# A packed table word per tile, and unguarded tiles up to the 64th, in a mixture-of-experts stage

## The chip, the cores and the metric

The kernel runs on one core of one Trainium2 chip. The metric is the device time of one execution in microseconds (us). Beside the timed runs there is one profiled execution, from which all rows here are taken.

## The reference, cut to what matters

Two layers are applied to an activation `x` of 4 x 512 tokens with 512 channels. Each layer runs a gated mixing over time and then a feed-forward part that is added to `x`. The feed-forward of layer 0 is a quantised dense one; that of layer 1 is a mixture of experts, and the change is in it:

```python
w, sel = _routing(x, gate_w)                      # top 4 of 32 experts per token, weights normalised
cw_large = zeros((T, 32)).at[rows, sel].add(w)
cw_small = zeros((T, 16)).at[rows, sel // 2].add(w)
large = _moe(x, Wg, Wu, Wd, cw_large)             # 512 -> 192 -> 512 per expert
small = _moe(x, cWg, cWu, cWd, cw_small)          # 512 -> 128 -> 512 per pair of experts
return large + 0.05 * small
# _moe: a = silu(x @ Wg[e]) * (x @ Wu[e]) * cw[:, e];  sum over e of a @ Wd[e]
```

## The kernel before

The program has four stages: `setup`, `mix` (the mixing of both layers), `bitnet_route` (layer 0's feed-forward and the routing of layer 1) and `experts`. The routing sorts the 2048 x 4 = 8192 choices of (token, expert) into lists per expert, and the lists into tiles of 128 rows; an expert with n choices gets n/128 tiles, rounded up, and at least one. So there are at least 64 tiles and at most `LISTED` = 96. With the data used here 80 tiles are worked on (the added rows go out in 80 indirect transfers).

At the end of `bitnet_route` VectorE (DVE) works out a table with one row per tile: `tile_expert` (which expert), `tile_col` (which column of the list), `tile_next` (the expert whose weights are to be prepared now, which is the expert after next, or 0 for none) and `tile_first` (does an expert begin). TensorE (PE) transposes its four columns into one partition (L843), and DVE copies them out (L1230). `tile_end` is the number of tiles, made even.

In `experts` each engine runs its own loop over the tiles, and only semaphores tie the loops together. In step t:

- **PE** turns the rows of tile t+1 (L1477, `ps_rows_T`), makes the gate product of tile t with the transposition of the hidden values of tile t-1 in its middle (`ps_e_gate`, L1513), the up product of t (`ps_e_up`) and the down product of t-1 (`ps_e_out`). Every float32 product is made of three: high by high, low by high, high by low (L1486 to L1488), with the operands split into a high and a low part.
- **ScalarE (ACT)** makes the high parts: of the turned rows (L1557), of the hidden values (L1566), then the silu (L1570), then high parts of weights (`prepare_high`, L1551), then copies the result out of PSUM (L1580).
- **DVE** makes the low parts in this order: the row weight and the rows of t+1 (L1610, L1612), the hidden values of t-1 (L1620, L1622), the hidden values of t themselves (L1628, L1630, which needs the up product), then low parts of weights (`prepare_low`, L1599 and L1601).
- **GpSimd (POOL)** gathers the rows of a tile five tiles ahead and adds the result of tile t to the output in an indirect transfer (L1438).
- **SyncE (SP)** streams the weights of the experts in, three experts deep, waiting for the low parts that free a stage.

The weights of an expert are prepared in three parts, each at its own tile: the gate part when a tile's own `tile_next` asks for it, the up part one tile later, the down part two tiles later. So after its own work ACT and DVE each ask three times per step, every time with a load from the table:

```python
def called_for(eng, t, prepare, part):            # part of t, of t-1 and of t-2
    n = look(eng, S["tile_next"], t, 0, E - 1)    # look: a value_load from SBUF into a register, L1312
    with eng.If(n > 0):                           # L1337
        prepare(n, part, t)
```

A fourth load on DVE, of `tile_expert`, picks the column of the row weight. PE loads `tile_expert` twice per step, POOL loads three values.

`steps` runs tile 0 to 3 as straight code, tiles 4 to 31 in a loop of four tiles per turn (L1321), and tiles from 32 to 95 in a second loop (L1324) in which every pair of tiles stands under an `If` on the tile count (L1326). After the loops the last tile's down product is made. POOL's loop is built in the same way.

Of the kernel before, what the change touches and what calls it, by code (L numbers as in the profile page):

```python
# [19 lines left out]
F32 = mybir.dt.float32  # L20
# [23 lines left out]
E = 32  # L44
K = 4
# [3 lines left out]
SMALL_SCALE = 0.05  # L49
LISTED = TOKENS * K // P + E  # L50
JT = TOKENS // P

# [3 lines left out]
def done(n):  # L56
    return n + LEAD
# [510 lines left out]
def bitnet_route(nc, A, S):  # L568

    with ExitStack() as ctx:
        def sb(name, shape, dt):
            return ctx.enter_context(nc.sbuf_tensor(name, shape, dt))
# [24 lines left out]
        ps_y = ps("ps_down", [P, 512], F32)  # L598
# [4 lines left out]
        ps_tab = ps_gate[0]  # L603
# [39 lines left out]
        before = sb("before", [P, 2, E], F32)  # L643
# [18 lines left out]
        passed_n = hp[:, 1, 5*E:6*E]  # L662
        tab = sb("tile_table", [P, 4], F32)
        start = sb("tile_start", [P, 1], F32)
# [29 lines left out]
        tabled = sem("r_tabled")  # L694
# [51 lines left out]
        def _(pe):  # L746
# [248 lines left out]
        def _(dve):  # L995
# [220 lines left out]
            then(v.tensor_tensor(valid[:], valid[:], first[:], ALU.mult))  # L1216
            v.scalar_tensor_tensor(out=tab[:, 2:3], in0=tab[:, 0:1], scalar=2.0, in1=valid[:], op0=ALU.add, op1=ALU.mult).then_inc(tabled, 1)

# [9 lines left out]
            dve.wait_ge(tab_turned, 1)  # L1228
            for k, name in enumerate(("tile_expert", "tile_col", "tile_next", "tile_first")):
                v.tensor_copy(S[name][:], ps_tab[0:1, k * P:(k + 1) * P])  # L1230

def experts(nc, A, S):
# [7 lines left out]
    with ExitStack() as ctx:  # L1241
# [165 lines left out]
        def _(pool):  # L1407
# [33 lines left out]

            end = look(pool, S["tile_end"], 0, E, LISTED)
            pool.wait_ge(S["x_stored"], 16 * (TILES + 1))
# [7 lines left out]
            with pool.Fori(1, E // XS - 1) as four:  # L1451
# [3 lines left out]
            with pool.Fori(E // XS - 1, LISTED // XS) as four:  # L1455
                for n in range(0, XS, 2):
                    with pool.If(end > four * XS + n + XS):
                        for par in range(2):
                            gather(four * XS + n + par + XS + 1, (n + par + 1) % XS)
                    with pool.If(end > four * XS + n):  # L1460
                        for par in range(2):
                            add(four, n + par)
            for n in range(XS):
                pool.wait_ge(gathered[n], 16 * (E // XS + (n < 1)))
            for n in range(XS):
# [76 lines left out]
        def _(act):  # L1542
# [16 lines left out]
            def step(four, n, t=None, nxt=True, prev=True, mid=True):  # L1559
                t, par = four * XS + n if t is None else t, n % 2  # L1560
                if nxt:
                    rows_high(t + 1, 1 - par)
                if prev:
                    act.wait_ge(a_turned, done(t))
                    act.wait_ge(down_done, done(t - 2))
                    nc.scalar.activation(ah[:, 1 - par, :], ps_a[:], ACT.Copy).then_inc(ah_done, 1)  # L1566
                if mid:
                    act.wait_ge(gate_done, done(t + 1))
                    act.wait_ge(a_done, done(t - 1))
                    nc.scalar.activation(sg[:, par, :], ps_g[par][:], ACT.Silu).then_inc(silu_done, 1)  # L1570
                    called_for(act, t, prepare_high, GATE)
                    if prev:
                        called_for(act, t - 1, prepare_high, UP)
                    if not isinstance(t, int) or t > 1:
                        called_for(act, t - 2, prepare_high, DOWN)
                if prev:
                    act.wait_ge(down_done, done(t))

                    act.wait_ge(added[(n - 1) % XS], (four + (n - 1) // XS) * 16 + 16)
                    nc.scalar.activation(y[:, (n - 1) % XS, :], ps_y[1 - par][:], ACT.Copy).then_inc(y_done, 1)  # L1580

# [9 lines left out]
        def _(dve):  # L1591
# [12 lines left out]

            def rows_low(four, n):
                t, par = four * XS + n, n % 2
                e = look(dve, S["tile_expert"], t, 0, E - 1)
                dve.wait_ge(a_done, done(t - 1))
                dve.wait_ge(gathered[n % XS], (four + n // XS) * 16 + 16)
                nc.vector.tensor_copy(weight[:, par:par + 1], x[:, n % XS, bass.ds(C + e, 1)])  # L1610
                dve.wait_ge(xh_done, done(t + 1))
                nc.vector.tensor_tensor(xl[:, par, :], ps_x[:], xh[:, par, :].bitcast(F32), ALU.subtract).then_inc(xl_done, 1)  # L1612

            def step(four, n, t=None, nxt=True, prev=True, mid=True):
                t, par = four * XS + n if t is None else t, n % 2
                if nxt:
                    rows_low(four, n + 1)
                if prev:
# [4 lines left out]
                if mid:  # L1623
# [9 lines left out]
                                                   op0=ALU.mult, op1=ALU.mult).then_inc(a_done, 1)  # L1633
                    called_for(dve, t, prepare_low, GATE)
                    if prev:
                        called_for(dve, t - 1, prepare_low, UP)
                    if not isinstance(t, int) or t > 1:
                        called_for(dve, t - 2, prepare_low, DOWN)

# [8 lines left out]
def program(nc, A, out):  # L1648
    with ExitStack() as ctx:
# [26 lines left out]
        assert LISTED + 1 <= P  # L1676
        for name in ("tile_expert", "tile_col", "tile_next", "tile_first"):
            keep(ctx, name, [1, P], I32)
# [45 lines left out]
```

## Time and profile before

| what | us |
|---|---|
| median of 3 runs (lowest, highest) | 1125.05 (1124.84, 1125.29) |
| profiled execution, its own time | 1123.7 |
| its span from first to last instruction | 1122.0 |
| PE busy in it | 934.3 (83%) |
| DVE busy / ACT busy / POOL busy | 767.9 / 690.7 / 628.0 |
| mean granted PE clock, share of full | 0.956 |

Register, branch and semaphore instructions don't count as busy: an engine that does only those is shown as idle until "issue". In the chain of waits they appear with a q behind the engine's name. The ends of matmuls are modelled, so steps are measured from start to start.

### The profile page before, as it was taken

The numbers are of one execution on the slowest core, as the hardware profiler recorded it, in microseconds if no ns is written. First come the engines' busy times: TensorE is split into PE (matmuls) and PEld (weight loads), VectorE is DVE, ScalarE is ACT, GpSimd is POOL, SyncE is SP. The second block draws the span as 40 slices with busy tenths as digits, with TensorE's granted clock in tenths as the row PEclk, the third lists the DMA queues.
The fourth block names the chain that finished last, engine by engine and source line by source line (L and its number), as shares of the span: only waits on it lengthen the run. The fifth ranks groups of instructions, "written<-read, shape, count | busy, mean of one in ns | idle before, by whom it ended". The sixth has DMA issues, their size and how long they took to land.

```text
span 1122.0 us, 27070 instructions
## 1 busy us (share of the span) xinstructions
PE 934.3 (83%) x5991; PEld 763.4 (68%) x6017; DVE 767.9 (68%) x1597; ACT 690.7 (62%) x1196; POOL 628.0 (56%) x660
## 2 busy tenths in 40 slices
PE   4988788928999999841999999998998979998893
PEld 4988688914455555431888788887887868787683
DVE  6999799828899999963634746455556376555741
ACT  4988688958888888732634646454555365455631
POOL 3789799825477777754354445444444534444431
PEclk9999899969999999965999999999999999999997
DMA  6354423040111101118965775859576568767542
GB/s 207 134 192 149 161 87 142 31 169 11 39 39 38 39 30 39 39 39 223 286 139 128 181 174 113 218 121 232 117 179 175 120 165 222 183 151 197 118 63 28
DMA packets 107492, 143.51 MB, mean 128 GB/s; under 512 B 14848, under 2 KB 64896, under 8 KB 107296
## 3 DMA queue, kind: packets, MB, share of 16 engines
q1 hardware_dynamic: 87248, 98.88, 28.0%
q0 software_dynamic: 20176, 43.84, 20.6%
q8 instruction: 29, 0.48, 0.2%
q14 instruction: 39, 0.32, 0.1%
HBM read 112.22 MB, written 30.46 MB: 127 GB/s over the span
## 4 chain that ended last, share of the span: by engine, by line
PE 41%; issue 6%; DVEq 2%; DVE 2%; SPq 1%; DMA 1%; ACT 1%; ACTq 0%; POOL 0%; POOLq 0%
PE ps_e_gate L1486 4%; PE ps_rows_T L1477 4%; PE ps_e_gate L1488 4%; PE ps_e_gate L1487 4%; PE ps_e_out L1486 4%; PE ps_e_up L1486 4%; PE ps_e_up L1487 4%; PE ps_e_up L1488 4%; PE ps_e_out L1488 3%; PE ps_e_out L1487 3%; PE ps_hidden_T L1513 2%; PE ps_e_out L1490 2%; PE ps_e_out L1491 1%; DVEq L1312 1%; DMA e_stage_down<-in_L_ffn_Wd 1%
## 5 line engine op out<-in xcount | busy, mean ns | idle before, releaser
L1438 POOL DMA_INDIRECT out<-s_x,e_target x80 | 132.0, 1649 | 226.6 <-issue 160.0
L1422 POOL DMA_INDIRECT s_x<-rows,e_index x81 | 92.2, 1138 | 74.9 <-POOL e_index L1419 70.9
L1580 ACT ACTIVATE s_x<-ps_e_out 128x512 f32<-128x512 f32 x80 | 47.3, 591 | 114.5 <-PE ps_e_out L1491 113.5
L1486 PE MATMUL ps_e_gate<-e_gate_up_high,e_rows_T_high 128*128 x320 | 113.6, 355 | 0.0
L973 POOL DMA_INDIRECT lists<-token_of,place x64 | 78.2, 1222 | 49.8 <-DVE place L1108 34.1
L960 POOL TENSOR_TENSOR hidden_ln<-hidden,s_ln 128x512 f32<-128x512 f32 x64 | 83.6, 1318 | 39.9 <-DVE hidden L1040 24.3
L1599 DVE TENSOR_TENSOR e_gate_up_low<-e_stage_gate_up,e_gate_up_high (+1 forms) x64 | 61.4, 960 | 58.6 <-ACT e_gate_up_high L1551 34.9
L1488 PE MATMUL ps_e_gate<-e_gate_up_high,e_rows_T_low 128*128 x320 | 99.6, 311 | 0.0
L1487 PE MATMUL ps_e_gate<-e_gate_up_low,e_rows_T_high 128*128 x320 | 99.6, 311 | 0.0
L1486 PE MATMUL ps_e_up<-e_gate_up_high,e_rows_T_high 128*128 x320 | 99.4, 311 | 0.0
L1487 PE MATMUL ps_e_up<-e_gate_up_low,e_rows_T_high 128*128 x320 | 99.1, 310 | 0.0
L1488 PE MATMUL ps_e_up<-e_gate_up_high,e_rows_T_low 128*128 x320 | 99.0, 309 | 0.0
L1551 ACT ACTIVATE e_gate_up_high<-e_stage_gate_up (+1 forms) x64 | 54.0, 844 | 70.2 <-SPq L1389 37.5
L1477 PE MATMUL ps_rows_T<-s_ident,s_x 128*128 128x128 f32 x324 | 52.8, 286 | 51.0 <-issue 24.6
L1477 PEld LDWEIGHTS ps_rows_T<-s_ident,s_x 128*128 128x128 f32 x324 | 35.6, 142 | 80.9 <-issue 56.6
L1486 PE MATMUL ps_e_out<-e_down_high,e_hidden_T_high 128*128 x160 | 68.1, 425 | 26.2 <-issue 18.8
L332 PE MATMUL ps_den<-s_ident,forward 128*128 128x128 f32 x256 | 53.6, 292 | 35.4 <-DVE backward L519 18.6
L1610 DVE COPY e_row_weight<-s_x 128x1 f32 x81 | 12.2, 151 | 102.7 <-issue 102.6
L1628 DVE SCALAR_TENSOR_TENSOR e_hidden<-ps_e_up,e_row_weight,e_silu 128x256 f32<-128x256 f32 x80 | 38.7, 484 | 54.3 <-PE ps_e_up L1488 29.9
L787 PE MATMUL ps_gate<-s_wT,f_quant_T 128*128 128x512 bf16 x241 | 66.1, 391 | 3.5 <-ACT f_quant_T L865 2.7
L792 PE MATMUL ps_up<-s_wT,f_quant_T 128*128 128x512 bf16 x255 | 67.5, 387 | 0.1
L332 PEld LDWEIGHTS ps_den<-s_ident,forward 128*128 128x128 f32 x256 | 40.3, 198 | 39.5 <-issue 28.4
(217 smaller groups left out, 3124.8 us busy)
## 6 DMA issues: line engine op xcount, KB each, us to landing
e_stage_gate_up<-in_L_ffn_Wg SPq DMA_DIRECT2D x32, 384.0 KB, 6.3
e_stage_gate_up<-in_L_ffn_Wu SPq DMA_DIRECT2D x32, 384.0 KB, 7.4
s_x<-in_gate_T SPq DMA_DIRECT2D x16, 512.0 KB, 5.2
s_x<-in_up_T SPq DMA_DIRECT2D x16, 512.0 KB, 5.0
s_x<-in_down_T SPq DMA_DIRECT2D x16, 512.0 KB, 4.8
e_stage_down<-in_L_ffn_Wd SPq DMA_DIRECT2D x32, 256.0 KB, 5.1
e_stage_down<-in_L_ffn_Wd SPq DMA_DIRECT2D x64, 128.0 KB, 5.7
key<-in_side_T SPq DMA_DIRECT2D x16, 256.0 KB, 5.2
```

The source lines that it names most:

```text
L332: nc.tensor.matmul(out[:, here], fwd[q][l][:, here], S["ident"][:], start=True, stop=False)
L787: last = nc.tensor.matmul(ps_gate[n % 2][:], qT[:, par, k, :], S["wT"][0][:, k, n * 512:(n + 1) * 512], start=(k == 0), stop=(k == CT - 1))
L792: last = nc.tensor.matmul(ps_up[n % 2][:], qT[:, par, k, :], S["wT"][1][:, k, n * 512:(n + 1) * 512], start=(k == 0), stop=(k == CT - 1))
L960: nc.gpsimd.tensor_tensor(hp[:, par, n * 512:(n + 1) * 512], h[:, n % 2, :], S["ln"][:, n * 512:(n + 1) * 512], ALU.mult).then_inc(hp_done, 1)
L973: nc.gpsimd.indirect_dma_start(S["lists"], bass.IndirectOffsetOnAxis(place[par][:, k:k + 1], 0), token[par][:], None, bounds_check=P * 512 ...
L1422: nc.gpsimd.indirect_dma_start(x[:, n, :], None, S["rows"], bass.IndirectOffsetOnAxis(idx[:, n:n + 1], 0), bounds_check=TOKENS + P - 1).th ...
L1438: nc.gpsimd.indirect_dma_start(S["out"], bass.IndirectOffsetOnAxis(to[:, n:n + 1], 0), y[:, n, :], None, bounds_check=TOKENS + P - 1, oob_ ...
L1477: last = nc.tensor.transpose(ps_x[:, k * P:(k + 1) * P], x[:, n % XS, k * P:(k + 1) * P], S["ident"][:])
L1486: nc.tensor.matmul(out, lhs_hi[:, at], rhs_hi(k), start=(k == 0), stop=False)
L1487: nc.tensor.matmul(out, lhs_hi[:, at], rhs_lo(k), start=False, stop=False)
L1488: last = nc.tensor.matmul(out, lhs_lo[:, at], rhs_hi(k), start=False, stop=(k == parts - 1 and stacked is None))
L1599: last = nc.vector.tensor_tensor(lo, src, hi.bitcast(F32), ALU.subtract)
```

## The change

Three things are changed, all of them for the `experts` stage.

First, the third table row becomes a packed word: `tile_next` of tile t in bits 0 to 4, of t-1 in bits 5 to 9, of t-2 in bits 10 to 14, and the expert of tile t+1 in bits 15 to 19. DVE scales three columns of the table for it, and PE adds up four shifted products in the place of one transposition. ACT and DVE load the word once per step; `called_for` takes a field of it by division and remainder on the register.

Second, the order on DVE: `rows_low` makes the low part of the rows first, then loads the word, takes the expert from it, and copies the row weight last, with the semaphore that told of the low rows now on the copy. ACT loads the word ahead of the silu.

Third, tiles up to the 64th run without an `If` (there are always 64), and the loop with `If`s begins at the 65th, on PE, ACT, DVE and POOL. The last step on ACT picks its output buffer by a register.

```diff
+FULL = TOKENS * K // P
...
-            for k in range(4):
-                last = nc.tensor.transpose(ps_tab[0:1, k * P:(k + 1) * P], tab[:, k:k + 1], S["ident"][:])
-            last.then_inc(tab_turned, 1)
+            for k in (0, 1, 3):
+                nc.tensor.transpose(ps_tab[0:1, k * P:(k + 1) * P], tab[:, k:k + 1], S["ident"][:])
+            word = ps_tab[0:1, 2 * P:3 * P]
+            nc.tensor.matmul(word, tab[:, 2:3], S["ident"][:], start=True, stop=False)
+            nc.tensor.matmul(word[:, 1:P], tab[:, 4:5], S["ident"][:, 0:P - 1], start=False, stop=False)
...
-            end = look(eng, S["tile_end"], 0, E, LISTED)
+            end = look(eng, S["tile_end"], 0, FULL, LISTED)
...
-            with eng.Fori(1, E // XS) as four:
+            with eng.Fori(1, FULL // XS) as four:
                 for n in range(XS):
                     step(four, n)
-            with eng.Fori(E // XS, LISTED // XS) as four:
+            with eng.Fori(FULL // XS, LISTED // XS) as four:
...
-        def called_for(eng, t, prepare, part):
-
-            n = look(eng, S["tile_next"], t, 0, E - 1)
+        def word_of(eng, t):
+
+            return look(eng, S["tile_word"], t, 0, E ** 4 - 1)
+
+        def called_for(eng, word, t, prepare, part):
+
+            n = (word // E ** part) % E
             with eng.If(n > 0):
                 prepare(n, part, t)
+
+        def expert_after(word):
+
+            return word // E ** 3
...
                 if mid:
+                    word = word_of(act, t)
                     act.wait_ge(gate_done, done(t + 1))
...
-                e = look(dve, S["tile_expert"], t, 0, E - 1)
+                dve.wait_ge(xh_done, done(t + 1))
+                nc.vector.tensor_tensor(xl[:, par, :], ps_x[:], xh[:, par, :].bitcast(F32), ALU.subtract)
+                word = None if before is None else word_of(dve, before)
+                e = 0 if before is None else expert_after(word)
                 dve.wait_ge(a_done, done(t - 1))
                 dve.wait_ge(gathered[n % XS], (four + n // XS) * 16 + 16)
-                nc.vector.tensor_copy(weight[:, par:par + 1], x[:, n % XS, bass.ds(C + e, 1)])
-                dve.wait_ge(xh_done, done(t + 1))
-                nc.vector.tensor_tensor(xl[:, par, :], ps_x[:], xh[:, par, :].bitcast(F32), ALU.subtract).then_inc(xl_done, 1)
+                nc.vector.tensor_copy(weight[:, par:par + 1], x[:, n % XS, bass.ds(C + e, 1)]).then_inc(xl_done, 1)
+                return word
...
-                    called_for(dve, t, prepare_low, GATE)
-                    if prev:
-                        called_for(dve, t - 1, prepare_low, UP)
-                    if not isinstance(t, int) or t > 1:
-                        called_for(dve, t - 2, prepare_low, DOWN)
+                    for part in (GATE, UP, DOWN):
+                        called_for(dve, word, t - part if not isinstance(t, int) or t >= part else 0, prepare_low, part)
```

## Rows read from the trace of the kernel before

**Rows 1.** Busy time by stretch: us busy (x instructions) per engine, clock, DMA share, GB/s.

```profile
700.00:750.00 50.00, 48.26 (x294) 42.41 (x293) 24.84 (x56) 23.11 (x43) 23.39 (x31) 1.00 0.70 163
```

**Rows 2.** Timeline of PE: where step 1 and step 79 begin (start, length).

```profile
536.79 0.63 PE L1477 MATMUL ps_rows_T<-s_ident,s_x 128*128 128x128 f32 x4 [0.93 <-DVE e_rows_T_low L1612]
...
1094.31 0.65 PE L1477 MATMUL ps_rows_T<-s_ident,s_x 128*128 128x128 f32 x4 [0.25 <-issue]
```

**Rows 3.** Timeline of PE: a step without delay.

```profile
571.36 0.39 PE L1491 MATMUL ps_e_out<-e_down_low,e_hidden_T_high 128*128 x1
571.59 0.60 PE L1477 MATMUL ps_rows_T<-s_ident,s_x 128*128 128x128 f32 x4
...
575.88 0.39 PE L1486 MATMUL ps_e_out<-e_down_high,e_hidden_T_high 128*128 x1
...
577.86 0.32 PE L1477 MATMUL ps_rows_T<-s_ident,s_x 128*128 128x128 f32 x1
```

**Rows 4.** Timeline of PE: a step with both delays.

```profile
775.05 0.31 PE L1488 MATMUL ps_e_up<-e_gate_up_high,e_rows_T_low 128*128 x1
776.42 0.49 PE L1486 MATMUL ps_e_out<-e_down_high,e_hidden_T_high 128*128 x1 [1.06 <-issue]
...
779.40 0.43 PE L1477 MATMUL ps_rows_T<-s_ident,s_x 128*128 128x128 f32 x2 [0.85 <-issue]
```

**Rows 5.** Waits from 520 us on: us in total, times, longest.

```profile
ACT s_x L1580 <- PE ps_e_out L1491: 113.5, 47, 5.6
DVE e_row_weight L1610 <- issue: 102.6, 53, 4.1
...
PE ps_e_out L1486 <- issue: 18.8, 22, 3.0
```

**Rows 6.** Timeline of DVE: a step that prepares a down part.

```profile
769.40 0.49 DVE L1628 SCALAR_TENSOR_TENSOR e_hidden<-ps_e_up,e_row_weight,e_silu 128x256 f32<-128x256 f32 x1 [1.48 <-PE ps_e_up L1488]
...
772.96 0.69 DVE L1601 SCALAR_TENSOR_TENSOR e_down_low<-e_stage_small_down,e_down_high  x1 [2.81 <-issue]
...
775.88 0.29 DVE L1622 TENSOR_TENSOR e_hidden_T_high<-ps_hidden_T,e_hidden_T_high 64x128 fp32r<-64x128 f32 x1
```

**Rows 7.** Timeline of DVE: a step that prepares nothing.

```profile
671.82 0.48 DVE L1628 SCALAR_TENSOR_TENSOR e_hidden<-ps_e_up,e_row_weight,e_silu 128x256 f32<-128x256 f32 x1 [1.29 <-PE ps_e_up L1488]
...
675.60 0.15 DVE L1610 COPY e_row_weight<-s_x 128x1 f32 x1 [3.04 <-issue]
...
676.74 0.29 DVE L1622 TENSOR_TENSOR e_hidden_T_high<-ps_hidden_T,e_hidden_T_high 64x128 fp32r<-64x128 f32 x1
```

**Rows 8.** Line 1312 (the look): ns min/median/max, first and last start.

```profile
L1312 DVEq FUSED_REGOPS  x481: 53/190/218, 527.1 to 1101.1; - x161
...
L1312 DVEq TENSOR_LOAD <-s_tile_next x237: 298/309/1155, 536.3 to 1100.8; - x119
...
L1312 PEldq TENSOR_LOAD <-s_tile_expert x160: 296/304/1182, 526.5 to 1103.5; - x160
```

**Rows 9.** Branches, by line: ns min/median/max.

```profile
L1337 DVEq COMPARE_BRANCH  x237: 43/56/74, 536.9 to 1101.4; - x119
...
L1326 PEldq COMPARE_BRANCH  x32: 67/71/210, 746.3 to 1102.9; - x32
```

**Rows 10.** Groups by line from 520 us on: busy us, mean ns.

```profile
L1599 DVE TENSOR_TENSOR e_gate_up_low<-e_stage_gate_up,e_gate_up_high (+1 forms) x64 | 61.4, 960 | 58.6 <-ACT e_gate_up_high L1551 34.9 <-issue 23.5
```

**Rows 11.** Chain of waits at the end: start, us.

```profile
1098.92 0.09 DVE e_hidden L1628
...
1105.96 0.42 DVE e_hidden_T_low L1620
```

**Rows 12.** Timeline where the routing ends.

```profile
505.96 0.27 DVE L1230 CAST s_tile_first<-ps_gate 1x128 int32<-1x128 f32 x1
...
508.42 0.32 SPq L738 DMA_DIRECT2D s_list<-lists  x1
```

**Rows 13.** Timeline of PE: the longest delay of the stage.

```profile
924.09 0.79 PE L1486 MATMUL ps_e_out<-e_down_high,e_hidden_T_high 128*128 x1 [3.00 <-issue]
```

More of the change, by code:

```diff
@@ L841, in _ @@
             pe.wait_ge(tabled, 1)
-            for k in range(4):
-                last = nc.tensor.transpose(ps_tab[0:1, k * P:(k + 1) * P], tab[:, k:k + 1], S["ident"][:])
-            last.then_inc(tab_turned, 1)
+            for k in (0, 1, 3):
[3 more added lines that the diff above has]
+            nc.tensor.matmul(word[:, 1:P], tab[:, 4:5], S["ident"][:, 0:P - 1], start=False, stop=False)
+            nc.tensor.matmul(word[:, 2:P], tab[:, 5:6], S["ident"][:, 0:P - 2], start=False, stop=False)
+            nc.tensor.matmul(word[:, 0:P - 1], tab[:, 6:7], S["ident"][:, 1:P], start=False, stop=True).then_inc(tab_turned, 1)
         @block.scalar
@@ L1228, in _ @@
             dve.wait_ge(tab_turned, 1)
-            for k, name in enumerate(("tile_expert", "tile_col", "tile_next", "tile_first")):
+            for k, name in enumerate(("tile_expert", "tile_col", "tile_word", "tile_first")):
                 v.tensor_copy(S[name][:], ps_tab[0:1, k * P:(k + 1) * P])
@@ L1440, in add @@
                                              compute_op=ALU.add).then_inc(added[n], 16)
-            end = look(pool, S["tile_end"], 0, E, LISTED)
+            end = look(pool, S["tile_end"], 0, FULL, LISTED)
             pool.wait_ge(S["x_stored"], 16 * (TILES + 1))
@@ L1450, in _ @@
                 add(0, n)
-            with pool.Fori(1, E // XS - 1) as four:
+            with pool.Fori(1, FULL // XS - 1) as four:
                 for n in range(XS):
@@ L1454, in _ @@
                     add(four, n)
-            with pool.Fori(E // XS - 1, LISTED // XS) as four:
+            with pool.Fori(FULL // XS - 1, LISTED // XS) as four:
                 for n in range(0, XS, 2):
@@ L1570, in step @@
                     nc.scalar.activation(sg[:, par, :], ps_g[par][:], ACT.Silu).then_inc(silu_done, 1)
-                    called_for(act, t, prepare_high, GATE)
-                    if prev:
-                        called_for(act, t - 1, prepare_high, UP)
-                    if not isinstance(t, int) or t > 1:
-                        called_for(act, t - 2, prepare_high, DOWN)
+                    for part in (GATE, UP, DOWN):
+                        called_for(act, word, t - part if not isinstance(t, int) or t >= part else 0, prepare_high, part)
                 if prev:
                     act.wait_ge(down_done, done(t))
-                    act.wait_ge(added[(n - 1) % XS], (four + (n - 1) // XS) * 16 + 16)
-                    nc.scalar.activation(y[:, (n - 1) % XS, :], ps_y[1 - par][:], ACT.Copy).then_inc(y_done, 1)
+                    if mid:
+                        act.wait_ge(added[(n - 1) % XS], (four + (n - 1) // XS) * 16 + 16)
+                        to_row = y[:, (n - 1) % XS, :]
+                    else:
+                        act.wait_ge(added[1], four * 16 + 16)
+                        act.wait_ge(added[3], four * 16)
+                        to_row = y[:, bass.ds((t + XS - 1) % XS, 1), :].rearrange("p a c -> p (a c)")
+                    nc.scalar.activation(to_row, ps_y[1 - par][:], ACT.Copy).then_inc(y_done, 1)
             for part in (GATE, UP, DOWN):
@@ L1616, in step @@
                 if nxt:
-                    rows_low(four, n + 1)
+                    word = rows_low(four, n + 1, before=t)
                 if prev:
@@ L1633, in step @@
                                                    op0=ALU.mult, op1=ALU.mult).then_inc(a_done, 1)
-                    called_for(dve, t, prepare_low, GATE)
-                    if prev:
-                        called_for(dve, t - 1, prepare_low, UP)
-                    if not isinstance(t, int) or t > 1:
-                        called_for(dve, t - 2, prepare_low, DOWN)
+                    for part in (GATE, UP, DOWN):
+                        called_for(dve, word, t - part if not isinstance(t, int) or t >= part else 0, prepare_low, part)
             for part in (GATE, UP, DOWN):
@@ L1676, in program @@
         assert LISTED + 1 <= P
-        for name in ("tile_expert", "tile_col", "tile_next", "tile_first"):
+        for name in ("tile_expert", "tile_col", "tile_word", "tile_first"):
             keep(ctx, name, [1, P], I32)
```

11 lines of the change are left out of this document (7 added, 4 removed).

## The prediction

> **What bounds the kernel now.** I read the windows first. In the experts stage PE is busy 48 of 50 us at full clock [rows 1], which looks like a stage bound by PE. But the ends of matmuls are modelled, so I went to the timeline of PE and measured from start to start. A step without delay takes 577.86 - 571.59 = 6.27 us, 0.34 of it from the last down matmul to the next transposition; where that edge is shortest it is 0.23 (571.36 to 571.59), so the floor is 6.16 [rows 3]. Steps 1 to 78 take 1094.31 - 536.79 = 557.5 us [rows 2]; at the floor they would take 78 x 6.16 = 480.5. So 77 us are lost, and the timeline puts them in two places, of which rows 4 show one step. Ahead of the down product PE waits: 775.05 to 776.42 is 1.37 where 0.15 is the pace. Summed over the 78 steps this excess is 29.7 us. At the edge between steps, over 0.23 each, it is 36.1 us. Some 11 us are left in groups that run slower after a wait.
>
> Who makes PE wait ahead of the down product? It needs the low half of the hidden values from DVE. In the step of rows 6 DVE finishes it at 775.88 + 0.29 = 776.17, and PE starts 0.25 later [rows 4]. So the chain on DVE, from the hidden values of one tile to the low half of them, took 776.17 - 769.40 = 6.77 us, where about 6.16 - 0.25 - 0.1 = 5.8 are to be had. Of that, 2.81 is idle, "issue": DVE's sequencer working through three table loads and three branches ahead of the first preparation [rows 6]. The same idle time stands before the row weight, 102.6 us in all [rows 5]. A step that prepares nothing takes 676.74 + 0.29 - 671.82 = 5.21, just short enough, and 3.78 of it goes by until the row weight, with four loads [rows 7]. So DVE's sequencer, with VectorE itself half idle [rows 1], sets PE's pace wherever weights are prepared.
>
> The edge I put down to PE's own sequencer: between the last down matmul and the transposition it makes two table loads of 304 ns [rows 8] with their checks, about 1.9 us (estimate from that row and the gaps in the chain of waits), and it can begin only when the down product has been let go. So a late DVE causes most of this loss too.
>
> **The change part by part.** *Loads on DVE.* One asking costs (3.78 - 0.14) / 4 = 0.91 us in rows 7, of which the load is 0.309 and the check 0.19 [rows 8], the branch 0.056 [rows 9]. What replaces it is a division and remainder on a register and the same branch. No row shows this split; the nearest is the register work of that line, 53 to 218 ns [rows 8]. With the branch and the gaps (0.2 to 0.3) it comes to 0.3 to 0.55; I take 0.4, since powers of two are simple, so three askings fall from 2.73 to 1.2: 1.5 us less per step, bounds 1.1 to 1.8. The fourth load moves behind the low rows and partly runs beside them (0.69 us for the rows), which may give 0.5 more where DVE is busy preparing.
>
> *What this makes of the chain.* A gate or up part is 0.96 + 0.69 less overlap, 1.57 [rows 10]; a down part 1.9 [rows 6]. Counting parts in DVE's timeline, of 80 steps 23 prepare nothing, 18 one gate or up part, 12 a down part, 9 two gate or up parts, 12 one of each and 6 all three. Today their chains are 5.2, 5.9, 6.8, 6.9, 7.5 and 8.4 us against 5.8. After: the light ones fall to 4.9 (they then hang on PE's own transposition of the hidden values in mid gate), the double ones to 5.4 and 5.7 (0.84 hidden values + parts + 1.4 for rows, weight and low halves), and all three to 7.25, since 0.84 + 5.0 + 1.4 is DVE's own work. So 6 steps still delay PE by 1.4, that is 8.4 us. The worst stretch, with PE 3.00 idle at 924.09 [rows 13], waits in the chain for weights that SP may only load when DVE has freed a stage: 3.5 stay there, and 2 in the first steps. Delay ahead of the down product: 29.7 - 14 = 15.7 gained.
>
> *The edge.* With the low half ready at 4.9 the sequencer lets the down product go, needs 0.8 to issue it and 1.9 for its loads: 7.6 against the 8.0 (a step of 6.16 and a down product of some 1.87) at which PE finishes. So light steps lose about 0.1, double ones 0.5, triple ones 1.3: 53 x 0.1 + 21 x 0.5 + 6 x 1.3 = 23.6, against 36.1: 12.5 gained. The slower groups go from 11 to about 7: 4 gained.
>
> *`If`s.* 16 are removed on each engine. Their price on PE is 71 ns with some 0.15 of gaps [rows 9], or 2 to 4 us if all of it lay at the edge; it is inside the 12.5. The Trainium skill (Advanced Engine Details and Errata, Control Flow Timing) puts a compare-and-branch at about 108 ns; by that the 16 would be worth 1.7 us.
>
> *The end.* DVE takes 1105.96 - 1098.92 = 7.0 us from the last hidden values to their low half [rows 11], in three askings and the passing of 4 empty turns of the loop, which stay: 1.5 gained.
>
> *The table.* Three matmuls and three small DVE operations more, under 1.5 us, but DVE is done at 506.2 and SP goes on at 508.42, when the scattered lists have landed [rows 12]: nothing, and up to 1.5 lost if those landed early.
>
> *ACT* loses two loads of three; it waits 113.5 us for PE's down product [rows 5], so that gains nothing by itself, but its high parts come earlier and DVE doesn't wait for them. *POOL* loses its `If`s; it gathers five tiles ahead, so nothing waits for that: nothing. The row weight now comes after the low rows, and with it the signal on which PE's gate product, the next turn and POOL's gather wait. PE needs it some 3 us later; if that cover were gone, each step would pay the look, 0.7.
>
> *Sum.* 15.7 + 12.5 + 4 + 1.5 = 33.7 us. From the profiled 1123.7 that gives 1090.0; the median stands 1.35 above it: **1091 us**.
>
> **The rivals.**
>
> *A, PE keeps its edges.* If they come from PE's own loads, which don't change and take up to 1182 ns [rows 8], only 15.7 + 4 + 1.5 = 21 are gained: 1104. For it: edges stand also after steps without any wait (0.34 in rows 3). Against: they are larger after a wait (rows 4).
>
> *B, more is hidden.* If the double steps hide wholly, and the edges but for the triple ones, 26 of the 77 are left: 49.5 with the end's 1.5 less 1 for the table: 1076.
>
> *C, the weight stream takes over.* SP works its queue in order. If staging is late by 0.5 us more for each of 30 experts, 15 come off the gain: 1106. Rows 13 speak for it, but only one stretch is as bad.
>
 By that rule the time would stay; the trace shows DVE idle while the loads run.
>
> *E, slower.* The look now stands on DVE between the low rows and the low half. If its load is as long as the longest (1155 ns, rows 8) in most steps, and no overlap comes, the low half of a light step comes at 4.9 + 0.85 + 0.5 = 6.25, 0.45 late, and the edge another 0.9 late: 53 steps x 1.35 = 72 lost against the 34 and the 5 that they lose now, or 1125 + 33 = 1158. It decides once the look costs 1 us in more than half of the steps; the median load says it doesn't.
>
> **How the numbers follow.** The forecast 0.58, A 0.17, B 0.10, C 0.09, D 0.03, E 0.03. The likeliest one's own range is 1083 to 1100, from the bounds of the split (1.1 to 1.8 per step). Taking in A and most of C above and half of B below gives 1077 to 1107. Faster by over 0.2%, which is about what a measurement of this kernel can tell from none (2.3 us): 0.94. Within: 0.03. Slower: 0.03.
>
> **What would show it.** Right: DVE's idle time before the row weight falls from 102.6 to under 60; PE's step in light stretches is 6.2 to 6.4; the excess ahead of the down product stays only in steps with three parts; the tail of DVE is 5.5. Wrong: edges as large as before (A); DVE waiting for high parts or ACT for staging (C); the low half of light steps later than 5.2 after the hidden values (E). The forecast fails if the split on registers costs as much as a load.

## The result, and the profile after

| | before | after |
|---|---|---|
| median (lowest, highest), us | 1125.04 (1124.84, 1125.29) | 1079.56 (1078.70, 1080.77) |
| profiled execution / its span, us | 1123.7 / 1122.0 | 1080.13 / 1078.4 |
| mean granted PE clock, share of full | 0.956 | 0.954 |

The ratio is 0.9596, 95% interval 0.9580 to 0.9613: 45.5 us faster. The forecast was 1091; the time lies inside the stated range (1077 to 1107), but 11.4 below the forecast and below the range of the forecast's own mechanism (1083 to 1100). It is nearer to rival B (1076).

The timeline of PE in the changed kernel, where step 1 and step 79 begin, and the first matmul of two steps between which nothing is late (start, length), answers to [rows 2, 3]:

```profile
536.10 0.52 PE L1493 MATMUL ps_rows_T<-s_ident,s_x 128*128 128x128 f32 x3 [2.41 <-DVE e_row_weight L1633]
...
569.24 0.62 PE L1493 MATMUL ps_rows_T<-s_ident,s_x 128*128 128x128 f32 x4
...
575.43 0.60 PE L1493 MATMUL ps_rows_T<-s_ident,s_x 128*128 128x128 f32 x4
...
633.27 0.65 PE L1493 MATMUL ps_rows_T<-s_ident,s_x 128*128 128x128 f32 x4 [0.58 <-issue]
...
1050.61 0.39 PE L1507 MATMUL ps_e_out<-e_down_low,e_hidden_T_high 128*128 x1
1051.02 0.43 PE L1493 MATMUL ps_rows_T<-s_ident,s_x 128*128 128x128 f32 x2
```

Steps 1 to 78 take 514.9 us, where they took 557.5. A light step is 6.19, next to the floor of 6.16. The row at 633.27 is an edge that is left (an edge is the time from the last down matmul of a step to the first transposition of the next; sums of edges count what is over the shortest, 0.23): it stands where PE's loop makes a turn.

The waits of the changed kernel from 520 us on (us in total, times, longest) answer to [rows 5]:

```profile
ACT s_x L1600 <- PE ps_e_out L1507: 129.1, 69, 5.3
DVE e_rows_T_low L1628 <- ACT e_rows_T_high L1573: 67.2, 43, 2.9
...
DVE e_row_weight L1633 <- issue: 17.3, 49, 0.4
...
DVE e_down_low L1621 <- ACT e_down_high L1567: 10.9, 14, 1.2
PE ps_rows_T L1493 <- issue: 10.0, 23, 0.9
PE ps_e_out L1502 <- issue: 8.1, 5, 3.1
```

DVE's idle time ahead of the row weight is gone (102.6 to 17.3). It now stands ahead of the low rows, where DVE waits for ACT: DVE is early. PE's wait ahead of the down product is 8.1 in 5 steps, where it was 18.8 in 22.

DVE in a step of the changed kernel that prepares a gate and a down part answers to [rows 6]:

```profile
805.86 0.48 DVE L1650 SCALAR_TENSOR_TENSOR e_hidden<-ps_e_up,e_row_weight,e_silu 128x256 f32<-128x256 f32 x1 [1.35 <-issue]
...
806.51 0.95 DVE L1619 TENSOR_TENSOR e_gate_up_low<-e_stage_gate_up,e_gate_up_high  x1
807.38 0.68 DVE L1619 TENSOR_TENSOR e_gate_up_low<-e_stage_small_gate_up,e_gate_up_high  x1
807.98 0.68 DVE L1621 SCALAR_TENSOR_TENSOR e_down_low<-e_stage_small_down,e_down_high  x1
...
810.39 0.14 DVE L1633 COPY e_row_weight<-s_x 128x1 f32 x1
...
810.88 0.29 DVE L1644 TENSOR_TENSOR e_hidden_T_high<-ps_hidden_T,e_hidden_T_high 64x128 fp32r<-64x128 f32 x1
```

There is no idle time between the parts, and the low half is ready 810.88 + 0.29 - 805.86 = 5.31 us after the hidden values, with one part more than in [rows 6], where it took 6.77. What an asking now costs is in the lines of the branch and of the register work (ns min/median/max; they answer to [rows 8, 9]):

```profile
L1349 DVEq COMPARE_BRANCH  x240: 43/56/74, 535.8 to 1056.5; - x120
...
L1349 DVEq FUSED_REGOPS  x160: 127/132/151, 537.6 to 1056.3; - x160
```

132 ns of register work and 56 of branch, with gaps some 0.35 us; three take about 0.9 to 1.0 where they took 2.73. The one load that is left stands between the low rows and the row weight.

The end, from the chain of waits (start, us), answers to [rows 11]:

```profile
1057.19 0.23 PE ps_e_out L1507
1057.42 3.30 issue
1060.72 0.91 PE ps_hidden_T L1529 x3
1061.73 0.50 ACT e_hidden_T_high L1582
1062.25 0.43 DVE e_hidden_T_low L1642
```

Before, DVE came last here. Now PE's own sequencer passes the four empty turns of the loop (3.30 "issue") before it turns the last hidden values. DVE's sequencer is through its own empty turns at 1060.8, hardly earlier than PE's, and waits 1.4 us more for what comes from PE and ACT.

### The profile page after: what moved, and what is told of

Its sections match the earlier page's. It is cut to its first block, busy times and chain, and to the rows that moved or that the text cites. A ratio compares the mean times of both kernels' runs of the same rounds, so it can differ in the third digit from the quotient of the medians.

```text
span 1078.4 us, 25950 instructions
## 1 busy us (share of the span) xinstructions
PE 924.9 (86%) x6023; PEld 765.7 (71%) x6024; DVE 765.1 (71%) x1600; ACT 689.5 (64%) x1196; POOL 627.9 (58%) x660
## 4 chain that ended last, share of the span: by engine, by line
PE 42%; issue 3%; SPq 2%; DVE 1%; DVEq 1%; DMA 1%; ACT 1%; ACTq 1%; POOL 0%; POOLq 0%
PE ps_e_gate L1502 4%; PE ps_e_gate L1504 4%; PE ps_e_gate L1503 4%; PE ps_e_up L1502 4%; PE ps_e_up L1503 4%; PE ps_e_up L1504 4%; PE ps_rows_T L1493 4%; PE ps_e_out L1502 3%; PE ps_e_out L1504 3%; PE ps_e_out L1503 3%; PE ps_hidden_T L1529 2%; PE ps_e_out L1506 2%; PE ps_e_out L1507 2%; DMA e_stage_gate_up<-in_L_ffn_Wu 1%; DVE e_gate_up_low L1619 1%
## 5 line engine op out<-in xcount | busy, mean ns | idle before, releaser
L1628 DVE TENSOR_TENSOR e_rows_T_low<-ps_rows_T,e_rows_T_high 128x512 fp32r<-128x512 f32 x81 | 55.6, 687 | 67.2 <-ACT e_rows_T_high L1573 67.2
L1493 PE MATMUL ps_rows_T<-s_ident,s_x 128*128 128x128 f32 x324 | 52.2, 285 | 33.3 <-DMA s_x<-rows,e_index 18.8
L1502 PE MATMUL ps_e_out<-e_down_high,e_hidden_T_high 128*128 x160 | 64.6, 404 | 11.5 <-issue 8.1
L788 PE MATMUL ps_gate<-s_wT,f_quant_T 128*128 128x512 bf16 x256 | 68.4, 391 | 2.3 <-ACT f_quant_T L870 2.3
L1582 ACT ACTIVATE e_hidden_T_high<-ps_hidden_T 128x384 fp32r<-128x384 f32 x80 | 39.3, 492 | 45.8 <-PE ps_hidden_T L1529 45.7
```

What stands on the lines that cost most here:

```text
L788: last = nc.tensor.matmul(ps_gate[n % 2][:], qT[:, par, k, :], S["wT"][0][:, k, n * 512:(n + 1) * 512], start=(k == 0), stop=(k == CT - 1))
L1493: last = nc.tensor.transpose(ps_x[:, k * P:(k + 1) * P], x[:, n % XS, k * P:(k + 1) * P], S["ident"][:])
L1502: nc.tensor.matmul(out, lhs_hi[:, at], rhs_hi(k), start=(k == 0), stop=False)
```

## The experiments

An asking is one look for a part to prepare, with its branch. **Theory 1** is the prediction's: the time was lost in DVE's asking between two tiles, and PE's edges shrink because the low half comes earlier. **Theory 2**: the edges are the `If`s. **Theory 3**: loads hold each other up, whichever engine makes them. Each run is given with its ratio to runs of the kernel before on the same chip, with the 95% interval; those runs had medians of 1122 to 1124 us and went from 1119 to 1128. Where two versions are compared, it is by their ratios times 1125.

### The words alone

```diff
-            end = look(eng, S["tile_end"], 0, FULL, LISTED)
+            end = look(eng, S["tile_end"], 0, E, LISTED)
...
-            with eng.Fori(1, FULL // XS) as four:
+            with eng.Fori(1, E // XS) as four:
```

(and so in the other loops)

> The words alone: everything of the change but the range in which the loops branch on the tile count, which is from the 33rd tile again, on the four engines. Theory 1, DVE's asking: nearly the whole gain is the time that DVE's sequencer no longer spends between two tiles, so it stays: 1084 us, the 4 us lost being 16 If's of some 0.3 us on PE where they stand at the edge of a step. Theory 2, the If's: PE's edges fell by 10.5 us in steps 32 to 63, where the If's went, and by 3.8 in steps 1 to 31, where none went, so 6.7 us or more are the If's: 1087 to 1090. Theory 3, the loads hold each other up, whichever engine makes them: as theory 1 here, 1084.

Measured: 1083.85 us, ratio 0.9658 (0.9633 to 0.9684), 7 us above the changed kernel with an uncertainty of about 3. So the words make some 38 us of the gain. The size of the `If`s fits theory 2's number as well as theory 1's within that uncertainty; the next run narrows it.

### The branches alone

```diff
-            with eng.Fori(1, E // XS) as four:
+            with eng.Fori(1, FULL // XS) as four:
```

(in the kernel before; and so in the other loops)

> The range of the branches alone: the kernel before, with its four loads, and branches on the tile count only from the 65th tile. Theory 1: 16 If's of some 0.15 to 0.3 us each, 1120 to 1123 us. Theory 2: 1115 to 1118. Theory 3: 1120 to 1123.

Measured: 1117.88 us, ratio 0.9955 (0.9939 to 0.9971): 5.1 us for 16 `If`s, 0.3 each, with an interval of 1.8 us either way. By the ratio that is 1119.9 (1118.1 to 1121.7): at the edge of theory 1 (1120 to 1123), with theory 2 (1115 to 1118) just outside the interval. From the timeline of PE, the edges of steps 32 to 63 sum up to 17.2 before, 11.4 here and 6.7 in the changed kernel. How much of the first 5.8 is the `If`s is open to some 2 us: the edges of steps 2 to 31, whose code is the same in both, are 9.0 before and 11.4 here. In the changed kernel those, where no `If` stood, fell as well, to 3.7.

### The word on DVE only, ACT with three loads

```diff
-  called_for(act, word, t - part ...
+  called_for(act, word if part == GATE else word_of(act, t), t - part ...
```

> As the changed kernel, but ACT loads the word anew for each of its three parts, so that it makes three loads per tile, as before the change; DVE makes one. Theory 1: ACT has time to spare, 1079.6 to 1081 us. Theory 3: a third of the loads that went were ACT's, so a third of the gain at the least goes with them, 1092 us or more. If ACT's high parts come late for DVE, DVE's waits for the high parts grow and the time lies between.

Measured: 1099.05 us, ratio 0.9775 (0.9749 to 0.9800): 20 us slower than the changed kernel. Theory 1 as put has fallen: with DVE's asking short, ACT has no time to spare. The number is within theory 3, which the runs with ACT's word alone decide.

### ACT as it was before

```diff
-                    word = word_of(act, t)
...
-                        called_for(act, word, t - part ...
+                            nn = look(act, S["tile_next"], t - part, 0, E - 1)
+                            with act.If(nn > 0):
+                                prepare_high(nn, part, t - part)
```

> As the changed kernel, but ACT asks as before the change, with three loads from a table of its own that holds a number per tile and no division (one small operation more builds that table after the routing). Theory 1b, in two steps: with DVE's asking short, ACT's asking ahead of the high parts is what DVE waits for next, so ACT's loads cost here what they cost in the last run but for the division, 1094 to 1099 us. Rival: it was the division on top of the loads, which ACT did not have before, that made the last run slow: 1080 to 1086. Theory 1 as first put (ACT has time to spare): 1080.

Measured: 1101.65 us, ratio 0.9815 (0.9788 to 0.9842). It wasn't the division: without it the time is no shorter than in the run before, and above the 1094 to 1099 expected. (In the run before, one of ACT's three loads stood ahead of the silu; here all three stand behind it. That this makes the difference wasn't tried.) Here is ACT in a step with a gate and a down part, then DVE in the same step (timelines of this run):

```profile
815.50 0.84 ACT L1570 ACTIVATE e_gate_up_high<-e_stage_gate_up  x1 [0.61 <-SPq L1408]
816.26 0.62 ACT L1570 ACTIVATE e_gate_up_high<-e_stage_small_gate_up  x1
818.09 0.63 ACT L1570 ACTIVATE e_down_high<-e_stage_small_down  x1 [1.22 <-PE ps_e_out L1510]
```

```profile
816.27 0.48 DVE L1655 SCALAR_TENSOR_TENSOR e_hidden<-ps_e_up,e_row_weight,e_silu 128x256 f32<-128x256 f32 x1 [1.42 <-issue]
...
820.20 0.69 DVE L1626 SCALAR_TENSOR_TENSOR e_down_low<-e_stage_small_down,e_down_high  x1 [1.44 <-ACT e_down_high L1570]
...
823.14 0.30 DVE L1649 TENSOR_TENSOR e_hidden_T_high<-ps_hidden_T,e_hidden_T_high 64x128 fp32r<-64x128 f32 x1
```

ACT stands idle for 1.22 us ahead of the down part. The releaser named, PE's down product, came last by the clock, but ACT's sequencer got to that wait only after its loads, and then waited no time there (17 ns). The rows of its loads from 814.4 to 818 are

```profile
L1323 ACTq TENSOR_LOAD <-s_tile_next x3: 277/324/777, 814.5 to 816.5; - x3
```

The third load, of 777 ns where most take 0.3 us, begins at 816.53, and its check and branch end at 817.6. DVE then waits 1.44 for the high part, and its low half comes 823.14 + 0.30 - 816.27 = 7.17 after the hidden values, against 5.31 in the changed kernel. There ACT goes through without a gap:

```profile
804.56 0.85 ACT L1567 ACTIVATE e_gate_up_high<-e_stage_gate_up  x1
805.32 0.61 ACT L1567 ACTIVATE e_gate_up_high<-e_stage_small_gate_up  x1
805.84 0.62 ACT L1567 ACTIVATE e_down_high<-e_stage_small_down  x1
```

The waits of this run sum it up:

```profile
DVE e_down_low L1626 <- ACT e_down_high L1570: 32.8, 19, 2.6
...
DVE e_row_weight L1638 <- issue: 16.3, 47, 0.4
```

DVE's own idle time has gone as in the changed kernel (16.3), and the wait for ACT's high down parts is 32.8 where the changed kernel has 10.9. **Theory 1b**: DVE and ACT ask for the same work side by side, and the later of the two sets the low half.

### ACT's word alone

The kernel before with ACT's three loads made one word; DVE, the order and the `If`s as before.

```diff
+                    word = word_of(act, t)
...
-                    called_for(act, t, prepare_high, GATE)
+                    for part in (GATE, UP, DOWN):
+                        called_for(act, word, t - part ...
```

> The kernel before with ACT's word alone: ACT loads one word per tile in place of three numbers; DVE's four loads, its old order and the If's from the 33rd tile stay. If ACT's loads count only once DVE's asking is short, 1122 to 1126 us. If ACT's loads held DVE back in the kernel before too, 1105 to 1115.

Measured: 1121.68 us, ratio 0.9992 (0.9976 to 1.0008): nothing. Its waits:

```profile
DVE e_row_weight L1633 <- issue: 100.6, 53, 3.6
...
DVE e_down_low L1624 <- ACT e_down_high L1570: 1.4, 2, 1.1
```

It is the mirror image. DVE hardly waits for ACT any more (1.4; the kernel before had 23.0, 12 times), but its own asking is as long as ever.

### The word on ACT only, DVE with four loads

```diff
-  called_for(dve, word, t - part ...
+  called_for(dve, word_of(dve, t), t - part ...
```

> As the changed kernel, but DVE loads the word anew for each of its three parts, four loads per tile in all, as before the change, and splits each one too; ACT makes one. Theory 1: the gain is lost but for the If's and the place of the first load, 1112 to 1122 us. Theory 3: ACT's share of the gain stays, 1105 us or less.

Measured: 1119.82 us, ratio 0.9965 (0.9950 to 0.9980). With the `If`s gone as well it is no better than the branches alone (0.9955). DVE splits each of its words here too, which costs it a little more than before. So here too ACT's loads cost nothing by themselves, and with the last two runs theory 3 falls: ACT has as many loads fewer as in the changed kernel, and nothing else got faster by it.

The middle of DVE's chain, from the hidden values of a tile to the low half, by what the step prepares (median us, from the timeline of DVE in each run), shows why both are needed:

| prepares | before | ACT's word alone | DVE's word, ACT as before | both (changed) | forecast |
|---|---|---|---|---|---|
| nothing | 5.5 | 5.4 | 5.1 | 4.8 | 4.9 |
| a gate or up part | 6.1 | 6.0 | 4.9 | 4.8 | 4.9 |
| a down part | 6.7 | 6.7 | 6.2 | 4.9 | 4.9 |
| two gate or up parts | 6.6 | 6.9 | 5.7 | 5.1 | 5.4 |
| one of each | 7.1 | 7.2 | 6.8 | 5.8 | 5.7 |
| all three | 8.2 | 8.2 | 8.1 | 7.5 | 7.25 |

### The old order on DVE

```diff
+                word = None if before is None else word_of(dve, before)
+                e = 0 if before is None else expert_after(word)
...
                 dve.wait_ge(xh_done, done(t + 1))
                 nc.vector.tensor_tensor(xl[:, par, :], ps_x[:], ...
-                word = None if before is None else word_of(dve, before)
-                e = 0 if before is None else expert_after(word)
```

(the row weight moves ahead of the low rows with it)

> As the changed kernel, but with the old order on DVE: the load of the word and the row weight ahead of the low rows. If the new place of the load matters, the load of 0.75 us stands in the chain again wherever DVE comes late to the low rows: 7 us at the steps with three parts, 1086, up to 1095 if the steps with two parts lose their cover too. If DVE has idle time ahead of the low rows in all but the steps with three parts (it waits 67 us there for ACT's high rows) and the signal for the row weight is no later, 1080 to 1083.

Measured: 1078.57 us, ratio 0.9598 (0.9577 to 0.9620). The order is worth nothing that can be measured: the load only takes up time in which DVE would wait for ACT. Its waits:

```profile
DVE e_row_weight L1631 <- issue: 44.9, 45, 1.9
...
DVE e_hidden_T_low L1642 <- ACT e_hidden_T_high L1582: 22.8, 48, 5.5
...
DVE e_rows_T_low L1633 <- ACT e_rows_T_high L1573: 17.1, 32, 0.9
```

The three make 84.8 us. In the changed kernel the row weight and the rows make 17.3 + 67.2 = 84.5, and the low half of the hidden values 6.1 more.

### A third load on PE

```diff
+                if mid and prev:
+                    third = look(pe, S["tile_expert"], t, 0, E - 1)
```

> As the changed kernel, with a third load of the expert per step on PE, whose value nothing uses. If PE's sequencer has some 0.4 us to spare in a step, as the sum of the prediction has it (7.6 of 8.0), a load with its check of 0.9 us costs about 0.5 in each of 78 steps: 1119 us. If PE's loads are wholly hidden behind the matmuls in its queue, and the edges left have another cause: 1080 to 1083.

Measured: 1112.72 us, ratio 0.9906 (0.9883 to 0.9929), 35 us above the changed kernel, or 0.45 in each of 78 steps. PE's wait at the edge, in this run:

```profile
PE ps_rows_T L1493 <- issue: 39.7, 68, 1.6
```

It is 39.7 in 68 steps, against 10.0 in 23. From the start of the third load to the sequencer's next instruction pass 0.64 us (median of 78 steps), so PE's sequencer has some 0.2 us of a step to spare, and a load more comes out of PE's time.

### One load on PE

```diff
+                two = look(pe, S["tile_expert"], t, 0, E * E - 1)
                 if mid:
-                    e = look(pe, S["tile_expert"], t, 0, E - 1)
+                    e = two % E
...
-                    e_prev = look(pe, S["tile_expert"], t - 1, 0, E - 1)
+                    e_prev = two // E
```

> As the changed kernel, but PE too takes one word per step, which holds the expert of the tile and of the tile before, in place of two loads. If what is left of PE's edges (15 us over the shortest) is its sequencer's work, most of it goes: 1066 to 1070 us. If it is the turn of the loop itself or other engines, 1077 to 1080.

Measured: 1067.06 us, ratio 0.9502 (0.9481 to 0.9523), 10.6 us below the changed kernel. The edges sum up to 1.0 us in this run, and to 15.5 in the changed kernel. PE's looks take 0.94 us of a step here, and 1.81 in the changed kernel (means, from the trace). The delays ahead of the down product are 14.2, against 10.9. That DVE has less time for a step would do that, but it isn't shown: the run with the old order has 14.0 without shorter steps.

### One load on PE in the kernel before

The same edit to PE, with DVE, ACT and the `If`s as before. (DVE's look takes the expert from the word by a remainder.)

```diff
-                e = look(dve, S["tile_expert"], t, 0, E - 1)
+                e = look(dve, S["tile_expert"], t, 0, E * E - 1) % E
```

> The kernel before, with DVE's and ACT's loads and the If's as they were, and only PE's two loads per step made one. If the edges of the kernel before are PE's own loads behind a low half that comes late, a sequencer that needs 0.9 less per step hides the light steps wholly and halves the edges of the others: some 18 to 22 of 35 us go at the edge, but DVE, which then has less time, gives some back ahead of the down product: 1105 to 1112 us. If the edges come from DVE's lateness alone, 1122 to 1125.

Measured: 1104.11 us, ratio 0.9843 (0.9815 to 0.9871). The edges fall from 35.4 to 5.0, more than the 18 to 22 expected, although DVE's low half comes as late as before; 12.1 come back ahead of the down product (29.7 to 41.8). Two waits of this run:

```profile
PE ps_e_out L1489 <- DVE e_hidden_T_high L1626: 16.1, 17, 2.2
...
PE ps_rows_T L1480 <- issue: 0.5, 1, 0.5
```

PE now stands ahead of the down product for DVE itself, and hardly ever at the edge.

### Eight steps per turn on PE

```diff
-            with eng.Fori(1, FULL // XS) as four:
-                for n in range(XS):
-                    step(four, n)
+                with eng.Fori(1, FULL // (2 * XS)) as eight:
+                    for n in range(2 * XS):
+                        step(eight * 2 + n // XS, n % XS)
```

(PE alone; steps 4 to 7 stand ahead of the loop)

> As the changed kernel, but PE's loop over the first 64 tiles takes eight steps per turn instead of four (the second four written out ahead of it), so that 7 of its 14 turns go. If the turn of the loop costs PE's sequencer what the edges at those places show (0.35 to 1.0 us each, 7 in all, and 0.1 more ahead of the gate product), 4 us go: 1075.5 us. If the edges there have nothing to do with the turn: 1079.6.

Measured: 1078.05 us, ratio 0.9597 (0.9573 to 0.9621), as the changed kernel. The edges at the seven places that lost their turn fell from 3.6 to 1.0, but those elsewhere rose by 1.7, and the delays ahead of the down product by 1.6. So a turn does seem to cost PE some 0.4 us there. Where the time went instead stays open, as sums of this size also differ between profiles where the code is the same.

### No empty turns at the end

The run with one load on PE, with this in addition:

```diff
-            with eng.Fori(FULL // XS, LISTED // XS) as four:
+            with eng.Fori(FULL // XS, (end + 2) // XS) as four:
```

(and so on POOL)

> The run with one load per step on PE, and the last loop of each engine ends with the last tile instead of going through four empty turns. If the empty turns stand in the path of the end (3.3 us of PE's sequencer between the last products and the turn of the last hidden values), 1063 to 1064.5 us; if ACT or POOL holds the end, 1067.

Measured: 1061.67 us, ratio 0.9454 (0.9431 to 0.9477), the fastest version, and faster than the 1063 to 1064.5 expected. The timeline of PE at its end:

```profile
1043.65 0.40 PE L1511 MATMUL ps_e_out<-e_down_low,e_hidden_T_high 128*128 x1
1043.89 0.49 PE L1534 MATMUL ps_hidden_T<-s_ident,e_hidden 128*128 128x128 f32 x3
```

The turn of the last hidden values follows the products at once; the 3.30 of "issue" are gone. The last down product is quicker too: 2.58 us from its first start to its last, against 3.34 in the changed kernel. There PE had stood idle for the 3.30, and its granted clock is 0.54 from 1060.7 to 1067.5, most of it at the lower level (1.2 GHz); here it is 0.87 from 1043.9 to 1048.0. In the chain of waits an earlier tile's add to the output now stands ahead of the last one:

```profile
1045.96 4.67 DMA out<-s_x,e_target
...
1051.51 1.57 POOL out L1458
```

## Why the prediction was right in direction and short in size

The sum, against the profiled spans (1122.0 - 1078.4 = 43.6 us). Edges are counted here from the end of step 1 to the start of step 79; the prediction's 36.1 had also the one ahead of step 1.

| term | forecast | measured |
|---|---|---|
| delay ahead of the down product | 15.7 | 29.7 - 10.9 = 18.8 |
| edges | 12.5 | 35.4 - 15.5 = 19.9 |
| slower groups and the rest of the steps | 4 | 3.9 |
| the end | 1.5 | 0.3 |
| ahead of step 1 | 0 | 0.7 |
| sum | 33.7 | 43.6 |

The row ahead of step 1 can't be put down to the change: in the profiles of all versions step 1 begins between 532.6 and 536.8.

*The bound* was read rightly: the chain on DVE between the hidden values and their low half. An asking fell from 0.91 to 0.35, by the side of 0.4.

*The chains* came out as forecast, in the table above: within about 0.3 us in every class. (The figures that the prediction has for before, 5.2 to 8.4, are up to 0.4 off the medians of that table.)

*ACT* is the step that failed in the mechanism. The prediction gave ACT's loads no term, as losing them "gains nothing by itself" and DVE doesn't wait for ACT's high parts, and put the whole shorter chain down to DVE's loads. Alone ACT's word gains nothing indeed (0.9992). But of the 40 us between the branches alone (0.9955) and the changed kernel (0.9596), DVE's word with ACT as before gives 15.7 (to 0.9815), and ACT's word on top of it 24.6. The forecast chains hold only because ACT's loads went in the same change, so it is luck that the number didn't suffer from this step. The waits of the kernel before had a row that spoke for it:

```profile
DVE e_down_low L1601 <- ACT e_down_high L1551: 23.0, 12, 2.8
```

For the gate and up parts [rows 10] have 34.9 us more. In 12 of the 30 steps with a down part DVE already waited for ACT, by up to 2.8 us. With DVE 1.5 us quicker and ACT as before, that wait grew to 32.8 in 19 steps.

*The edges* were mis-sized by 7.4 us, the largest miss of the sum. The prediction let 0.1 stay in a light step (53 steps), 0.5 in a double one (21) and 1.3 in a triple one (6). Measured, by the same classes: 0.1, 0.27 and 0.7. The idea behind the figures was that the sequencer can begin its loads only when a low half lets the down product go. The traces bear it out. Here the steps outside the turns of the loop are sorted by how long ahead of PE's down product the low half is ready, with the number of steps and the mean edge behind that product (over 0.23; from the timelines of PE and DVE):

| low half ahead by, us | before | changed | three loads on PE |
|---|---|---|---|
| 1.0 or more | 12, 0.05 | 47, 0.03 | 51, 0.50 |
| 0.8 to 1.0 | 8, 0.15 | 3, 0.12 | 1, 0.75 |
| 0.4 to 0.8 | 16, 0.40 | 2, 0.33 | 1, 1.54 |
| under 0.4 | 23, 0.52 | 7, 0.62 | 6, 1.29 |

What failed is how late the double steps were taken to be. The prediction counted from the hidden values, by which they come 0.5 to 0.8 later than the light ones. Yet in 15 of the 21 double steps of the changed kernel the low half is ready 0.8 us or more ahead of the down product, as in the light steps. Of these 15, 11 stand behind an edge or a delay of 0.3 us or more, and what PE loses there DVE has more time for. The 1.3 of the triple steps doesn't follow from the prediction's own terms either: 7.25 + 0.8 + 1.9, against a down product that also ends 1.4 later than at 8.0, leaves 0.55. Of the 15.5 that are left, 8.8 lie at the 18 places where a loop is entered or turns, and about 4 behind the triple steps.

That the edges are PE's two loads was right, and so was that a late DVE brings them out: take away either one, and half or more of the 35.4 goes (one load on PE: 30.4; the words alone, with PE's own instructions and `If`s as before: 18.0). Rival A had the right cause and the wrong conclusion. Here a third load on PE cost 0.45 us of its 0.64, and DVE's loads stood as idle time ahead of its work.
*The `If`s*: 5.1 us, or 0.3 each, against 2 to 4. The branch of such an `If` has a median of 71 ns on PE [rows 9], so most of the 0.3 is not the branch itself. Of the changed kernel's branches, those of an asking have a median of 45 ns on ACT and 56 on DVE, and those at the turn of PE's first loop 208. The Trainium skill (Advanced Engine Details and Errata, Control Flow Timing) has a compare-and-branch at about 108 ns, by which 16 would come to 1.7 us, an estimate. No branch row named here has that median, and the 16 cost more than that together.

*Delay ahead of the down product*: 10.9 stay, where 13.9 were to stay. Double steps hide wholly, as forecast. The six triple ones hold 9.3, the start the rest. The worst stretch, with 3.3 of the 9.3, is itself one of the six triple steps, so the prediction counted 1.4 of it twice (8.4 and 3.5). As a step it is as long as before (10.9 us): ACT waits there for weights that SP stages (changed kernel, timeline of ACT).

```profile
887.70 0.84 ACT L1567 ACTIVATE e_gate_up_high<-e_stage_gate_up  x1 [4.38 <-SPq L1405]
```

*The end* gained 0.3, not 1.5: the saved askings were DVE's, and PE's empty turns were right behind them. From the last hidden values to the start of their low half pass 1062.25 - 1055.65 = 6.6 us, where 7.0 were to fall to 5.5.

*Rival B* named the right event, edges that go but for the triple steps. Its sum is wrong: with 26 of the 77 left, 51 + 1.5 - 1 = 51.5 are gained and not 49.5, or 1073.5 us and not 1076. *C* (the weight stream) didn't come: ACT's waits for what SP stages are 34.6 us, against 43.2 before. Nor did *E* (the moved look): the old order gives the same time.

## What to carry to other kernels

Where two engines each find out for themselves what to do and one feeds the other, their delays run side by side: what one loses is hidden behind the other, and both together are worth more than the sum (ACT's word nothing measurable alone and 24.6 us after DVE's). Before a chain is shortened, look in the waits for the small row that already names the next engine. How late an operand is shows at the engine that needs it, not in the length of the chain that makes it. And count the register loads per step on every sequencer, that of TensorE too: packing its two into one was worth another 10.6 us, and letting the loop end with the data another 5.

## What the hardware showed that was not expected

A register load from SBUF takes about 0.3 us, and now and then four times that (1237 ns on PE in the changed kernel, 1271 on DVE in the run of the kernel before with one load on PE). The lines of the load in the changed kernel (ns min/median/max):

```profile
L1320 POOLq TENSOR_LOAD <-s_tile_col x161: 285/295/1132, 516.0 to 1059.2; - x161
...
L1320 PEldq TENSOR_LOAD <-s_tile_expert x160: 295/308/1237, 526.1 to 1059.9; - x160
...
L1320 ACTq TENSOR_LOAD <-s_tile_word x80: 273/279/289, 532.6 to 1053.0; - x80
L1320 DVEq TENSOR_LOAD <-s_tile_word x80: 299/306/326, 534.4 to 1052.5; - x80
```

With one load per tile, DVE's and ACT's are never long here; in the kernel before, with three and four, the longest were 1000 on ACT and 1155 on DVE [rows 8]. The long ones come on several engines at once: between 814.4 and 818 us of the run with ACT as before, ACT has one of 777 ns, PE one of 719 and POOL one of 950. What holds them wasn't tried, and it is not the number of loads alone: in the run with one load on PE, which makes fewer loads than the changed kernel, ACT's and DVE's longest were 927 and 966 ns again.
